# Queries and keys projected in chunks of 128 columns, feed-forward diagonals made by ScalarE, and a new order

### Which function is being tuned?

```python
x = x + tanh(g_xattn[0]) * autocorrelation(layernorm(x), ctx, ctx)      # 8 heads, top 8 lags
x = x + tanh(g_ffn[0]) * gated_experts(layernorm(x))                    # 64 experts of rank 8, top 16
x = x + tanh(g_xattn[1]) * attention(layernorm(x), ctx)                 # 16 heads of 96, 4 key/value heads
x = x + tanh(g_ffn[1]) * fp8_ffn(layernorm(x))                          # 512 -> 1792 -> 512

# attention: hidden = concatenate([context, latents])
q = (latents @ Wq.T).reshape(b, q_len, 16, 96)
k = (hidden @ Wk.T).reshape(b, s_len, 4, 96)
v = (hidden @ Wv.T).reshape(b, s_len, 4, 96)

# fp8_ffn: weights and activations go through fp8 and back, with one scale per row and chunk of 128
scale = maximum(amax(chunk), 0.0001) / 448
deq = fp8(chunk / scale) * scale
D = gelu(deq(X) @ deq(W0).T + bias0)
E = deq(D) @ deq(W1).T + bias1
```

### What was edited?

Queries and keys are projected in chunks of 128 columns: a chunk is one head of 96 and a third (32 columns) of the fourth head of its group. Three chunks take the place of four heads, and ScalarE puts the thirds together with three more copies, one for each. The columns of Wq and Wk are reordered on the host for it. The diagonals of the feed-forward activations are made by ScalarE, one activation for each chunk, instead of by GpSimd with one operation for a group, and the largest values that it reads as a scale are kept in fp32. The order of the work on all engines and of the loads is new; of it the loads are shown. Gains and gates of the layers move to the start.

```diff
-        f_xlargest = take("f_xlargest", [P, KD], BF16)
+        f_xlargest = take("f_xlargest", [P, KD])
...
-        f_largest = take("f_largest", [P, KF], BF16)
+        f_largest = take("f_largest", [P, KF])
...
             def keys(pe, to, tokens):
-                for g in range(KV):
-                    at = Q + g * HD
+                for m in range(GROUP - 1):
+                    at = Q + m * P
                     for c in range(KD):
-                        last = pe.matmul(to[0:HD, g * P:(g + 1) * P], wqkv[:, c, at:at + HD], tokens(c),
+                        last = pe.matmul(to[:, m * P:(m + 1) * P], wqkv[:, c, at:at + P], tokens(c),
                                          start=(c == 0), stop=(c == KD - 1))
                 return last
...
-            def queries(pe, t, g, heads):
+            def queries(pe, t, g, m):
                 n = t * KV + g
-                if heads[0] == 0:
+                if m == 0:
                     pe.wait_ge(attn_nT_sb, t + 1)
                     if n == 0:
                         pe.wait_ge(q_loaded, 16)
@@ -718,12 +718,11 @@
                         pe.wait_ge(attn_q_sb, n - 1)
                     elif t == 0:
                         pe.wait_ge(updated["mix"], T)
-                for h in heads:
-                    at = (g * GROUP + h) * HD
-                    for c in range(KD):
-                        last = pe.matmul(bank[n % 2][0:HD, h * P:(h + 1) * P], wqkv[:, c, at:at + HD], a_nT[:, c, :],
-                                         start=(c == 0), stop=(c == KD - 1))
-                if heads[-1] == GROUP - 1:
+                at = (g * (GROUP - 1) + m) * P
+                for c in range(KD):
+                    last = pe.matmul(bank[n % 2][:, m * P:(m + 1) * P], wqkv[:, c, at:at + P], a_nT[:, c, :],
+                                     start=(c == 0), stop=(c == KD - 1))
+                if m == GROUP - 2:
                     last.then_inc(attn_q, 1)
...
+            def keys(act, source, to):
+                source = by_head(source[:, 0:(GROUP - 1) * P])
+                act.copy(to[:, 0:GROUP - 1, :, :], source[0:HD, :, :, :])
+                for m in range(GROUP - 1):
+                    last = act.copy(to[m * THIRD:(m + 1) * THIRD, GROUP - 1, :, :], source[HD:P, m, :, :])
+                return last
+
             def keys_context(act, t):
                 act.wait_ge(attn_kc, t + 1)
-                act.copy(a_k[:, t, :, 1:3, :], bank[6][0:HD, :].rearrange("p (g b s) -> p g b s", b=2, s=SEQ))\
-                   .then_inc(attn_kc_sb, 1)
+                attn_act.keys(act, bank[6], a_k[:, t, :, 1:3, :]).then_inc(attn_kc_sb, 1)
...
             def keys_rows(act, t):
                 act.wait_ge(attn_kx, t + 1)
-                act.copy(a_k[:, t, :, 0:4:3, :], bank[5][0:HD, :].rearrange("p (g b s) -> p g b s", b=2, s=SEQ))\
-                   .then_inc(attn_kx_sb, 1)
+                attn_act.keys(act, bank[5], a_k[:, t, :, 0:4:3, :]).then_inc(attn_kx_sb, 1)
...
-                act.copy(a_q[:, n % 2, :, :, :].rearrange("p b h q -> p h b q"), by_head(bank[n % 2][0:HD, :]))\
-                   .then_inc(attn_q_sb, 1)
+                source = by_head(bank[n % 2][:, 0:(GROUP - 1) * P])
+                to = a_q[:, n % 2, :, :, :].rearrange("p b h q -> p h b q")
+                act.copy(to[:, 0:GROUP - 1, :, :], source[0:HD, :, :, :])
+                for m in range(GROUP - 1):
+                    last = act.copy(to[m * THIRD:(m + 1) * THIRD, GROUP - 1, :, :], source[HD:P, m, :, :])
+                last.then_inc(attn_q_sb, 1)
...
+            def diagonal_x(act, t):
+                act.wait_ge(ffn_x, t * FX + 2)
+                if t:
+                    act.wait_ge(ffn_xT, t)
+                for c in range(KD):
+                    last = act.activation(f_xdiag[:, c, :], ident16[:, :], ACT.Copy, scale=f_xlargest[:, c:c + 1])
+                last.then_inc(ffn_xdiag, 1)
+
+            def diagonal(act, t, g):
+                n = t * NG + g
+                act.wait_ge(ffn_d, n * FD + 2)
+                if t:
+                    act.wait_ge(ffn_dT, n - NG + 1)
+                for c in range(*GROUPS[g]):
+                    last = act.activation(f_diag[:, c, :], ident16[:, :], ACT.Copy, scale=f_largest[:, c:c + 1])
+                last.then_inc(ffn_diag, 1)
...
-        class ffn_pool:
-            def diagonal_x(pool, t):
-                pool.wait_ge(ffn_x, t * FX + 2)
-                if t:
-                    pool.wait_ge(ffn_xT, t)
-                pool.tensor_tensor(f_xdiag[:, :, :], ident16[:, :].unsqueeze(1).broadcast_to([P, KD, P]),
-                                   spread(f_xlargest[:, :]), ALU.mult).then_inc(ffn_xdiag, 1)
-
-            def diagonal(pool, t, g):
-                n = t * NG + g
-                a, b = GROUPS[g]
-                pool.wait_ge(ffn_d, n * FD + 2)
-                if t:
-                    pool.wait_ge(ffn_dT, n - NG + 1)
-                pool.tensor_tensor(f_diag[:, a:b, :], ident16[:, :].unsqueeze(1).broadcast_to([P, b - a, P]),
-                                   spread(f_largest[:, a:b]), ALU.mult).then_inc(ffn_diag, 1)
...
             load.tokens(sp, 0)
+            load.raw(sp, 0)
+            load.gate_values(sp)
+            load.unit_matrix(sp)
             load.router_keys(sp)
             load.table(sp, "of_context", "of_context", context_table_loaded)
             load.rows_of_context(sp, 0)
+            load.table(sp, "of_tokens", "of_tokens", tokens_table_loaded)
+            load.raw(sp, 1)
+            load.rows_of_context(sp, 1)
+            load.raw(sp, 2)
+            load.table(sp, "lags", "from128_swapped", tables_loaded)
             load.tokens(sp, 1)
-            load.table(sp, "of_tokens", "of_tokens", tokens_table_loaded)
-            load.raw(sp, 0)
-            load.unit_matrix(sp)
-            load.rows_of_context(sp, 1)
-            load.table(sp, "lags", "from128_swapped", tables_loaded)
-            load.raw(sp, 1)
+            load.w_kv(sp)
             load.context(sp)
-            load.w_kv(sp)
-            load.gate_values(sp)
+            load.raw(sp, 3)
             load.experts_b(sp)
-            load.raw(sp, 2)
-            load.w_q(sp)
-            load.raw(sp, 3)
             load.experts_a(sp)
             load.raw(sp, 4)
+            load.biases(sp)
             load.raw(sp, 5)
             load.raw(sp, 6)
+            load.w_q(sp)
             load.raw(sp, 7)
             load.raw(sp, 8)
-            load.w_o(sp)
             load.raw(sp, 9)
             load.raw(sp, 10)
+            load.w_o(sp)
             load.raw(sp, 11)
             load.raw(sp, 12)
-            load.biases(sp)
             load.raw(sp, 13)
...
+    in_chunks = np.array(
+        [[list(range(h * HD, (h + 1) * HD)) +
+          [g * GROUP * HD + (GROUP - 1) * HD + m * (P - HD) + n for n in range(P - HD)]
+          for m, h in enumerate(range(g * GROUP, (g + 1) * GROUP - 1))] for g in range(KV)]).ravel()
...
-        "Wqkv": np.concatenate([given[f"L1_xattn_W{n}"] for n in "qkv"]).T,
-
-        "Wo": given["L1_xattn_Wo"].T[np.array(
-            [[list(range(h * HD, (h + 1) * HD)) +
-              [g * GROUP * HD + (GROUP - 1) * HD + m * (P - HD) + n for n in range(P - HD)]
-              for m, h in enumerate(range(g * GROUP, (g + 1) * GROUP - 1))] for g in range(KV)]).ravel()],
+        "Wqkv": np.concatenate([given["L1_xattn_Wq"][in_chunks], given["L1_xattn_Wk"][in_chunks[:KV * HD]],
+                                given["L1_xattn_Wv"]]).T,
+        "Wo": given["L1_xattn_Wo"].T[in_chunks],
```

More of the change, by code:

```diff
@@ L1287, in _ @@
             moe_pe.times_b(pe, 1)
-            prep.turn(pe, 1, 1)
-            attn_pe.values_context(pe, 1)
+            prep.turn(pe, 2, 0)
             attn_pe.turn_x(pe, 0)
-            prep.turn(pe, 2, 0)
-            attn_pe.queries(pe, 0, 0, (0, 1))
             prep.turn(pe, 2, 1)
+            attn_pe.queries(pe, 0, 0, 0)
+            attn_pe.queries(pe, 0, 0, 1)
+            attn_pe.queries(pe, 0, 0, 2)
             attn_pe.keys_rows(pe, 0)
+            attn_pe.queries(pe, 0, 1, 0)
             prep.turn(pe, 3, 0)
-            attn_pe.queries(pe, 0, 0, (2, 3))
+            attn_pe.queries(pe, 0, 1, 1)
@@ L1297, in _ @@
             prep.turn(pe, 3, 1)
-            attn_pe.queries(pe, 0, 1, (0, 1))
+            attn_pe.queries(pe, 0, 1, 2)
+            attn_pe.queries(pe, 0, 2, 0)
             prep.turn(pe, 4, 0)
+            attn_pe.queries(pe, 0, 2, 1)
             attn_pe.score(pe, 0, 0)
-            attn_pe.queries(pe, 0, 1, (2, 3))
-            attn_pe.queries(pe, 0, 2, (0, 1))
+            attn_pe.queries(pe, 0, 2, 2)
+            prep.turn(pe, 4, 1)
             attn_pe.score(pe, 0, 1)
-            prep.turn(pe, 4, 1)
@@ L1305, in _ @@
             attn_pe.values_rows(pe, 0)
-            attn_pe.queries(pe, 0, 2, (2, 3))
-            attn_pe.queries(pe, 0, 3, (0, 1))
+            attn_pe.queries(pe, 0, 3, 0)
             prep.turn(pe, 5, 0)
```

(268 more changed lines are left out.)

114 lines of the change are left out of this document (47 added, 67 removed).

### Where does the old version spend its time?

The page is one execution under the profiler, slowest core; times in us unless marked ns, Lnnn a source line. Parts: engine busy times, 40 slices in busy tenths (PEclk is TensorE's granted clock), DMA queues, the critical chain, the costliest instruction groups (busy, mean ns, idle before and its releaser), DMA issues.

```text
span 194.4 us, 3044 instructions; the slowest of 8 cores (191.2 to 194.4 us)
## 1 busy us (share of the span) xinstructions
PE 168.3 (87%) x986; PEld 118.7 (61%) x986; DVE 160.8 (83%) x337; ACT 118.3 (61%) x342; POOL 51.2 (26%) x65
## 2 busy tenths in 40 slices
PE   1896999989899999998999999999989981295992
PEld 1452694555544599978997868678556441163661
DVE  1379969999999989978959699575999998979981
ACT  2145714704616586995797986885779946246561
POOL 1204000423203376222226222004426046206100
PEclk9999579999999999999999999999999998569699
DMA  5998899720010128980011110000000000000002
GB/s 111 220 316 272 303 311 296 273 62 0 5 54 0 54 54 231 268 311 7 2 19 40 55 47 10 0 0 0 2 5 0 0 0 0 0 0 0 3 0 108
DMA packets 7635, 16.72 MB, mean 86 GB/s; under 512 B 818, under 2 KB 1203, under 8 KB 7620
## 3 DMA queue, kind: packets, MB, share of 16 engines
q1 hardware_dynamic: 7620, 16.53, 27.9%
HBM read 16.00 MB, written 0.52 MB: 85 GB/s over the span
## 4 chain that ended last, share of the span: by engine, by line
PE 43%; DVE 31%; DMA 9%; issue 7%; ACT 5%; SPq 2%; POOL 1%; DVEq 0%; ACTq 0%; POOLq 0%
DMA u_raw<-in_W 9%; PE bank L724 7%; PE bank L779 5%; PE bank L670 5%; PE bank L949 4%; PE bank L580 4%; PE bank L676 3%; DVE wprod L521 3%; PE bank L742 2%; PE bank L919 2%; PE bank L765 2%; PE bank L564 2%; DVE u_q L343 2%; DVE f_q L1064 2%; ACT u_x L325 2%
## 5 line engine op out<-in xcount | busy, mean ns | idle before, releaser
L317 POOL TENSOR_TENSOR u_diag<-ident,u_largest 128x512 bf16<-128x512 bf16 x28 | 33.0, 1184 | 84.9 <-PE bank L358 59.7
L325 ACT ACTIVATE u_x<-u_raw,u_inv 128x128 f32<-128x128 bf16 x112 | 34.9, 395 | 3.0 <-DVE u_inv L308 2.6
L724 PE MATMUL bank<-a_nT,wqkv 128*96 128x128 f32 x256 | 30.1, 273 | 0.5 <-ACT a_nT L798 0.5
L724 PEld LDWEIGHTS bank<-a_nT,wqkv 128*96 128x96 f32 x256 | 28.6, 163 | 1.2 <-ACT a_nT L798 0.6
L779 PE MATMUL bank<-wo,a_o 128*128 128x512 f32 x48 | 22.3, 593 | 0.0
L367 ACT CAST w<-bank 128x512 fp32r<-128x512 f32 x28 | 16.3, 581 | 8.3 <-PE bank L358 8.2
L293 DVE TENSOR_REDUCE u_abs<-u_raw 128x8 bf16<-128x1024 bf16 x14 | 17.0, 1211 | 3.7 <-DMA u_raw<-in_W 3.7
L343 DVE TENSOR_TENSOR u_q<-u_x,u_power 128x1024 bf16<-128x1024 f32 x14 | 18.7, 1341 | 0.1
L358 PE MATMUL bank<-u_diag,u_q 128*128 128x128 bf16 x112 | 11.3, 226 | 3.6 <-ACT w L367 1.8
L335 DVE TENSOR_SCALAR u_power<-u_x 128x1024 uint16<-128x1024 uint16 x14 | 10.6, 756 | 4.4 <-ACT u_x L325 4.4
L358 PEld LDWEIGHTS bank<-u_diag,u_q 128*128 128x128 bf16 x112 | 8.5, 101 | 8.3 <-issue 5.9
(11 more groups left out here) (147 smaller groups left out, 343.5 us busy)
## 6 DMA issues: line engine op xcount, KB each, us to landing
u_raw<-in_W SPq DMA_DIRECT2D x14, 256.0 KB, 3.5
wqkv<-in_Wqkv SPq DMA_DIRECT2D x1, 3072.0 KB, 22.2
wo<-in_Wo SPq DMA_DIRECT2D x1, 3072.0 KB, 15.3
wqkv<-in_Wqkv SPq DMA_DIRECT2D x1, 1536.0 KB, 13.4
low_b<-in_B SPq DMA_DIRECT2D x1, 1024.0 KB, 15.4
low_a<-in_A SPq DMA_DIRECT2D x1, 1024.0 KB, 16.3
a_ctx<-in_ctxT SPq DMA_DIRECT2D x1, 768.0 KB, 9.0
xs<-in_x SPq DMA_DIRECT2D x2, 256.0 KB, 4.0
```

Of the source, the lines that this page charges most:

```text
L317: pool.tensor_tensor(u_diag[:, u % 2, part, :], ident16[:, :].unsqueeze(1).broadcast_to([P, KD, P]), spread(u_largest[:, u, part]), ALU.mu ...
L325: last = act.activation(u_x[:, u % XRING, c, :], u_raw[:, u % RING, c, :], ACT.Copy, scale=u_inv[:, u, c:c + 1])
L724: last = pe.matmul(bank[n % 2][0:HD, h * P:(h + 1) * P], wqkv[:, c, at:at + HD], a_nT[:, c, :], start=(c == 0), stop=(c == KD - 1))
```

### How fast was the old version?

| | |
|---|---|
| median of 3 runs | 198.3 us (196.02 to 198.79) |
| the profiled execution | 196.23 us, span of its slowest core 194.4 us |
| PE (TensorE matmul) busy | 168.3 us, 87% |
| PEld (its weight loads, overlapped) | 118.7 us, 61% |
| DVE (VectorE) busy | 160.8 us, 83% |
| ACT (ScalarE) busy | 118.3 us, 61% |
| POOL (GpSimd) busy | 51.2 us, 26% |
| chain that ended last | PE 43%, DVE 31%, DMA 9%, issue 7%, ACT 5% |

### What happened to the run time?

The edit saved 5.3% of the run time.

The changed kernel takes 186.8 us (median of 4 runs, 186.17 to 188.37) beside 198.6 us of the kernel before on the same chip. The medians lie 11.8 us apart. The ratio is 0.947, with a 95% interval of 0.932 to 0.963, which is 10.4 us. In some executions cores of one die show a lower granted clock and take some per cent longer, and the ratios leave such executions out while the medians of times keep them. The profiled execution took 186.81 us. Lines of the file moved: L724 of before is L723 now, L742 is L741, L779 is L778, L974 is L999 and L1047 is L1072.

What follows compares the result with a forecast made beforehand. TensorE was taken to bound the projections from 67.7 to 134.4 us, VectorE being as full at 40 to 60 and from 140 us. Terms -6 -1 -3 +1 = -9 us gave 189.3 us, range 184.5 to 194.5.

Steps and rivals of the forecast that it cites:

- Records and pace: Query and key projections: 288 matmul records instead of 384, still 0.109 us each at 128 columns, 10.5 us less TensorE work.
- How much lies on the path: Full attention stage: of 8.7 us saved on TensorE, 6 count on the path; VectorE and ScalarE keep part.
- The context's keys: Key projection between 23 and 41 us: 1.7 us less TensorE work, 1 us of the early part counted.
- The order counts as nothing: The new order of work and loads was given no gain or loss in the sum.
- The feed-forward diagonals: Feed-forward: five VectorE products freed from GpSimd's stretching, 3 of 3.5 us counted; ScalarE's extra 19 us charged at 1.
- The way to the other side: Query weights queued behind unit 6 land at 72 us, needed at 67.7; with half ScalarE's 19 us, 203 us; slower 0.03.

### Why was the prediction right, and which step missed?

The prediction was 189.3 us with a range of 184.5 to 194.5; the kernel took 186.8 us. It foresaw a gain of 9 us; 10.4 were measured by the ratio of 0.947, and 11.8 between the medians.

The main cause is the smaller number of matmuls, in an order of the other engines' work that lets TensorE use it. Three chunks of 128 columns instead of four heads of 96 take queries and keys from 384 matmul records to 288. In the new order the kernel took 195.6 us with heads and 186.8 with chunks (198.8 and 189.3 with GpSimd's diagonals): about 9 us either way. Of it 7.1 to 7.3 us came from the stretch between attention's start and the first tile's feed-forward, called the attention stretch below, which fell from 66.2 to 58.9 us.

- **Records and pace: held.** The prediction took 0.109 us a record and said that weights of 128 columns keep it. They come close: 24 records in 2.73 us and 16 in 1.79, so 0.112 to 0.114. That makes 384 x 0.109 - 288 x 0.112 = 9.6 us instead of 10.5, and TensorE's busy time fell by 9.2. The weight load went from 0.163 to 0.192 us a record and stays hidden. The Trainium skill, page "TensorE: Matmul & The Clock Gate", section "LDWEIGHTS (loading the stationary operand)", says that the load's duration goes with the number of columns and not with the depth. The trace agrees on the depth: the scores' weights of 96x128 and the projection's of 128x128 both load in 0.192 us. On the columns it agrees in direction: 96 to 128 made the load 18% longer, less than in proportion.
- **How much lies on the path: under-sized.** The prediction kept 6 of 8.7 us in the attention stage, because VectorE and ScalarE were at 16 to 17 us of 20. The chunks brought 7.1 to 7.3 us of that stretch, of 8.0 that 80 fewer records give by the measured pace (320 x 0.109 - 240 x 0.112). ScalarE took up the room, to 19.1 to 19.7 of 20, and TensorE was still idle for only 1.0 us of the stretch. The context's keys brought 1.6 us, where 1 was counted.
- **The order counts as nothing: this step failed.** Alone it does bring nothing (198.8 us against 197.4; attention begins 4.1 us later with it). But the chunks alone, in the old order, made the kernel slower, 201.5 us against 197.4: the attention stretch fell by 1.4 us instead of 7. In the old order ScalarE's copies of queries and VectorE's work on scores stand behind work on weight units, and TensorE, idle for 1.1 us of the stretch before, was idle for 5.7 (core 0). The prediction said that the chain runs through the projections from 67.7 us on. In the trace that it read this holds only from 92.4 us: before that the chain went through weight units, with a wait of 7.93 us for one that is loaded behind the output weights. So this second path was already as long as TensorE's there, on four of the eight cores. With the new order alone the chain lay on TensorE for 65.4 of 66.2 us on every core. The 6 us that the prediction put down to the chunks are those of chunks and order together. Why the chunks alone were not just no faster but slower is open: the median core ended 1.0 us earlier than before and the slowest 4.1 us later. Taking out most of the extra copies in the old order shortened that stretch by 1 to 2 us only, so it is not mainly the copies' own time. Which places of the new order matter most stays open, but for the loads: with the old loads put back, the changed kernel took 208.1 us: 12.3 us more before attention, where ScalarE waited for the gates until 21.6 us, and 6.5 more in it.
- **The feed-forward diagonals: held.** The prediction said that GpSimd's diagonals stretch a 128x4 product of VectorE from 0.19 to 0.89 us, that this is worth 3 us on the path, and that ScalarE's extra work costs 1. The product fell to 0.164 us and the diagonals brought 2.5 to 3.2 us net: 2.8 to 3.8 us between the two tiles' feed-forwards, 0.7 to 1.5 given back in the last stretch. ScalarE's busy time rose by 18.3 us, against 19 foreseen.
- **The way to the other side did not come about, by little.** The feared case was that the query weights, now queued behind weight unit 6, would come late, at 72 us. They were issued at 54.5 us and took 14.5 to land, at 69.0; the first projection began at 69.1. Its other input, the copy to `a_nT`, had been ready since 68.95, so the two came together. On core 3 the weights came 0.4 us behind that copy, and with GpSimd's diagonals in the same order up to 0.8 us. That is what is left of the feared case. Unit 3 is scaled earlier in the new order than the 62.3 us that the fear was reckoned from.

Luck had a part in the sum. Taken one after the other by their ratios, the new order cost 2.2 us, the chunks then brought 9.6 and ScalarE's diagonals 3.0, together 10.4. The prediction had 0, 7 and 2: what it counted too low for the chunks and the diagonals was partly paid for by the order, which it had left out.

### What carries over to other kernels?

Pack a projection's output columns to the full 128 of the array, across head borders: here the pace of an fp32 record hardly depends on its weights' columns (0.109 us at 96, 0.112 to 0.114 at 128), so fewer, fuller ones win, at the price of a few small copies. When work leaves the engine that is always last, an order by hand that was tuned around it goes stale: the other engines' queues become the path, and a real saving can measure as a loss until the order is made anew. A busy share near 100% doesn't rule out a second path of the same length: follow the chain on several cores. So judge such a change in both orders, and when it disappoints, look at what the freed engine now waits for before giving it up.

### What did the runs show of the hardware that was not expected?

- A VectorE product of 128x4 fp32 values takes 0.16 us by itself and 0.89 us beside a 1.04 us GpSimd product of 128x512, and ends with it. The reciprocal of 128x4 just ahead, beside which a diagonal starts as well, 0.05 us after it, keeps its 0.18 us. The normalisation to `f_n`, with one operand of 128x512, took 1.25 us beside a weight unit's diagonal and 0.55 without. With the feed-forward diagonals on ScalarE, VectorE's busy time was 147.8 us, with them on GpSimd 155.4, in the same order (core 0). The Trainium skill, page "SBUF — State Buffer", section "SBUF: two separate sides", says that VectorE's instructions with two SBUF inputs or in a two-port mode and GpSimd's instructions share a port pair as a lock, which whoever starts first holds for its whole length. The trace agrees for the products: they have two SBUF operands, start behind the diagonal, and end when it does.
- Cores that run the same program came 9 us apart with the chunks in the old order. On core 4, sixteen matmul records of the correlation took 3.67 us, on core 0 of the same run 2.00 us, both at 12 to 13 us from the start and both shown with a granted clock of 1.00. Cores 1 and 4, the last two to end, had begun 44 matmul records by 20 us, core 0 had begun 63.
